# Column numbers and two row blocks of the first half on GpSimd, and twenty products whose result is not read

### What is the reference?

```python
sx, ix = jax.lax.top_k(sim[0], TOPK)
sy, iy = jax.lax.top_k(sim[1], TOPK)
all_scores = (sx[..., :, None] + sy[..., None, :]).reshape(b, n, H, TOPK * TOPK)
scores, pk = jax.lax.top_k(all_scores, TOPK)
indices = jnp.take_along_axis(all_indices, pk, axis=-1)
wd, wu = down_embed[indices], up_embed[indices]
h = gelu_new(jnp.einsum('bnd,bnhkd->bnhk', x, wd))
h = jax.nn.softmax(scores, axis=-1) * h
out = jnp.einsum('bnhk,bnhkd->bnd', h, wu)
```

### Which lines change?

GpSimd computes the column numbers of the first half (three operations in place of VectorE's two) and row blocks 11 and 12 of its X, after the low parts of the weights; VectorE keeps 11 blocks. TensorE runs 20 products of 128 by 512 columns in 16 bit ahead of the expert products, on the zero-padded number tile, into a bank that the expert products then overwrite, and waits for GpSimd's rows too.

```diff
+        POOL_ROWS = 2
+        RUN_UP = 20
...
                 slots(0)
+                pe.wait_ge(slot_split, 1)
+                for n in range(RUN_UP):
+                    pe.matmul(bank[0], ident_h[:, :], eprod[:, 0, 0:4, :, :].rearrange("p n c k -> p (n c k)"), start=True, stop=True)
                 pe.wait_ge(built, 1)
                 pe.wait_ge(act_rows, 1)
+                pe.wait_ge(pool_rows, 1)
...
+                def first_columns():
+
+                    scaled_row = gap[:, 0, :, :].rearrange("p c k -> p (c k)")
+                    pool.wait_ge(rows_done, 1)
+                    chain.wait(chain.done(pool.tensor_scalar(scaled_row, rowid[:, 0, :, 0], -float(LO), None, ALU.mult)))
+                    chain.wait(chain.done(pool.tensor_tensor(colid[:, 0, :, 0], scaled_row, slot[:, 0, 1, :], ALU.add)))
+                    pool.tensor_scalar(colid[:, 0, :, 1], colid[:, 0, :, 0], 1.0, None, ALU.subtract).then_inc(cols_done, 1)
+
+                def first_rows():
+
+                    pool.wait_ge(rows_done, 2)
+                    for i in range(RS - ACT_ROWS[0] - POOL_ROWS, RS - ACT_ROWS[0]):
+                        ins = pool.tensor_scalar(X[:, 0, :, i, :], rowid[:, 0, :, :], float(RC * i), None, ALU.is_equal)
+                    ins.then_inc(pool_rows, 1)
...
                 slot_weights(0)
+                first_columns()
                 low_parts(0)
+                first_rows()
                 pair_experts(2)
                 pair_sums(3)
...
                 def columns(m):
 
-                    dve.wait_ge(rows_done, 2 * m + 1)
-                    chain.wait(chain.done(dve.scalar_tensor_tensor(out=colid[:, m, :, 0], in0=rowid[:, m, :, 0], scalar=-float(LO),
-                                                                   in1=slot[:, m, 1, :], op0=ALU.mult, op1=ALU.add)))
-                    chain.wait(chain.done(dve.tensor_scalar(colid[:, m, :, 1], colid[:, m, :, 0], 1.0, None, ALU.subtract)))
+                    if m == 0:
+                        dve.wait_ge(cols_done, 1)
+                    else:
...
                     for t in ROW_BLOCKS[m]:
-                        for i in range(RS - ACT_ROWS[m]):
+                        for i in range(RS - ACT_ROWS[m] - (POOL_ROWS if m == 0 else 0)):
                             ins = dve.tensor_scalar(X[:, m, t, i, :], rowid[:, m, t, :], float(RC * i), None, ALU.is_equal)
```

More of the change, by code:

```diff
@@ L255, in build @@
         found, paired = sem("found"), sem("paired")
-        act_rows = sem("act_rows")
+        act_rows, pool_rows, cols_done = sem("act_rows"), sem("pool_rows"), sem("cols_done")
         row_step = sem("row_step")
@@ L1225, in columns @@
                 def columns(m):
-                    dve.wait_ge(rows_done, 2 * m + 1)
-                    chain.wait(chain.done(dve.scalar_tensor_tensor(out=colid[:, m, :, 0], in0=rowid[:, m, :, 0], scalar=-float(LO),
-                                                                   in1=slot[:, m, 1, :], op0=ALU.mult, op1=ALU.add)))
-                    chain.wait(chain.done(dve.tensor_scalar(colid[:, m, :, 1], colid[:, m, :, 0], 1.0, None, ALU.subtract)))
+                    if m == 0:
+                        dve.wait_ge(cols_done, 1)
+                    else:
+                        dve.wait_ge(rows_done, 2 * m + 1)
+                        chain.wait(chain.done(dve.scalar_tensor_tensor(out=colid[:, m, :, 0], in0=rowid[:, m, :, 0], scalar=-float(LO),
+                                                                       in1=slot[:, m, 1, :], op0=ALU.mult, op1=ALU.add)))
+                        chain.wait(chain.done(dve.tensor_scalar(colid[:, m, :, 1], colid[:, m, :, 0], 1.0, None, ALU.subtract)))
                     for i in range(CS):
```

### What did one profiled run look like?

How to read it: one execution, slowest core, us unless ns; L and a number is a source line. 1 busy time by engine, 2 the same in 40 slices (tenths; PEclk the granted TensorE clock), 3 DMA queues, 4 the chain that set the end, 5 groups by cost and what they waited for, 6 DMA issues and landing times.

```text
span 133.8 us, 3255 instructions; the slowest of 8 cores (132.7 to 133.8 us)
## 1 busy us (share of the span) xinstructions
PE 107.2 (80%) x1070; PEld 89.9 (67%) x1070; DVE 113.9 (85%) x643; ACT 77.4 (58%) x176; POOL 68.1 (51%) x119
## 2 busy tenths in 40 slices
PE   5999997979999999999999996070003997879891
PEld 5988886778988989678988442050003996747890
DVE  1879899999997898973874999999999999999830
ACT  4069524586885967876165353809991114999501
POOL 4416786999899896873290875551006231200000
PEclk9999999999999999999999999965555589999999
DMA  4499899970000000000000000000000000000011
GB/s 128 134 261 294 287 339 329 321 264 7 5 2 0 0 0 7 0 0 0 0 5 0 2 0 0 2 0 0 2 0 0 7 5 0 0 0 5 5 39 39
DMA packets 3472, 8.34 MB, mean 62 GB/s; under 512 B 512, under 2 KB 1024, under 8 KB 3072
## 3 DMA queue, kind: packets, MB, share of 16 engines
q1 hardware_dynamic: 3312, 8.11, 19.2%
q10 hardware_dynamic: 144, 0.03, 0.1%
HBM read 7.88 MB, written 0.26 MB: 61 GB/s over the span
## 4 chain that ended last, share of the span: by engine, by line
PE 50%; DVE 30%; ACT 12%; POOL 3%; issue 2%; POOLq 0%; DVEq 0%; ACTq 0%
PE pair_bank L322 7%; DVE bidx L1185 6%; PE pair_bank L559 5%; PE low_bank L383 5%; PE out_bank L370 4%; PE low_bank L394 3%; DVE X L1250 3%; ACT distance L774 3%; PE out_bank L371 3%; ACT X L779 3%; PE out_bank L582 3%; DVE posu L1200 3%; PE mid_bank L559 3%; DVE best L1178 3%; DVE st L1000 3%; DVE eprod L1219 2%
## 5 line engine op out<-in xcount | busy, mean ns | idle before, releaser
L559 PE MATMUL pair_bank<-Yw,X 128*128 128x48 f16 (+2 forms) x256 | 8.7, 198 | 12.0 <-DVE X L1250 12.0
L559 PEld LDWEIGHTS pair_bank<-Yw,X 128*128 128x128 f16 x256 | 8.5, 106 | 12.4 <-DVE X L1250 12.3
L322 PE MATMUL pair_bank<-wc,xT_sb 128*128 128x256 f32 x64 | 16.4, 381 | 0.0
L834 POOL TENSOR_TENSOR rs<-ve,half_pow 128x4 f32<-128x4 f32 (+2 forms) x12 | 14.5, 1207 | 3.4 <-ACT ve L625 1.9
L636 ACT ACTIVATE scaled<-pair_bank,rs 128x256 f32<-128x256 f32 x31 | 12.6, 473 | 6.0 <-PE pair_bank L322 5.2
L1000 DVE BATCH_NORM_STATS2 st<-x_sb 128x6 f32<-128x128 f32 x60 | 13.5, 278 | 0.2
L370 PE MATMUL out_bank<-out_w_sb,gcos 128*128 128x128 f32 x60 | 12.2, 285 | 1.8 <-POOL gcos L885 1.8
L646 ACT ACTIVATE xn<-x_sb,sh,rs 128x128 f32<-128x128 f32 x30 | 12.3, 486 | 2.3 <-POOL sh L838 2.3
L885 POOL TENSOR_TENSOR gcos<-state,table 128x256 f32<-128x256 f32 x16 | 11.4, 729 | 2.5 <-DVE state L1083 1.8
L322 PEld LDWEIGHTS pair_bank<-wc,xT_sb 128*128 128x128 f32 x64 | 11.0, 190 | 1.1 <-ACT wc L667 0.2
L370 PEld LDWEIGHTS out_bank<-out_w_sb,gcos 128*128 128x128 f32 x60 | 9.1, 191 | 3.8 <-POOL gcos L885 3.6
(11 more groups left out here) (229 smaller groups left out, 288.9 us busy)
## 6 DMA issues: line engine op xcount, KB each, us to landing
x_sb<-x SPq DMA_DIRECT2D x8, 256.0 KB, 8.1
xT_sb<-xT SPq DMA_DIRECT2D x8, 256.0 KB, 9.1
key_sb<-key_w SPq DMA_DIRECT2D x1, 1296.0 KB, 14.0
wq_sb<-query_w SPq DMA_DIRECT2D x1, 1024.0 KB, 16.1
expert_sb<-expert_w SPq DMA_DIRECT2D x1, 1024.0 KB, 18.1
out_dram<-bias SPq DMA_DIRECT2D x2, 128.0 KB, 2.0
out_w_sb<-out_w SPq DMA_DIRECT2D x1, 128.0 KB, 6.1
w_in<-in_w SPq DMA_DIRECT2D x1, 96.0 KB, 2.7
```

What stands on the lines that cost most here:

```text
L322: m = pe.matmul(spec_p[c], xT_sb[:, g, c * P:(c + 1) * P], wc[:, :], start=True, stop=True)
L559: ins = pe.matmul(o[:, 0:w], hot(m, b * TB + t), Yt[:, first:first + w], start=(h == 0), stop=(h == 1))
L834: ins = pool.tensor_tensor(rs[:, k, c], ve[:, k, c], half_pow[:, c], ALU.pow)
```

### What were the times without the change?

| | |
|---|---|
| median of 3 runs | 135.52 us (135.5 to 135.96) |
| the profiled execution | 135.61 us, span of the slowest core 133.8 us (cores 132.7 to 133.8) |
| VectorE busy | 113.9 us (85%) |
| TensorE matmul busy | 107.2 us (80%) |
| ScalarE busy | 77.4 us (58%) |
| GpSimd busy | 68.1 us (51%) |
| chain that ended last | PE 50%, DVE 30%, ACT 12%, POOL 3% |
| GpSimd's memset of 128x5120 f16 (L945) | 4.36 us |
| granted TensorE clock, core 5, 88 to 98 us and 104 to 107 us | 0.50 and 0.50 |
| the same, core 0, 104 to 107 us | 0.86 |
| idle time of TensorE before its first expert product (L559) | 11.97 us |

### Did it help?

Slower: a run takes 0.85% more time than it did.

The kernel after takes 136.78 us (median of 6 runs, 136.51 to 136.93) against 135.63 us: 1.15 us longer, a ratio of 1.0085 with a 95% interval of 1.0073 to 1.0098. The profiled span of its slowest core is 135.1 us (cores 134.0 to 135.1).

The account below looks back on a forecast made before the run. VectorE was taken to bound the kernel until 102.38 us, then nearly level with TensorE. TensorE ending the number products 0.3 to 1 us later, with VectorE 1.2 us ahead but waiting, gave 136.1 us, range 134.3 to 137.8.

Parts of the forecast that it names:

- VectorE is saved 1.2 us on the path: First half: column numbers, 0.29 + 0.25 us, and two of 13 row operations, 2 x 0.34 us, leave VectorE.
- VectorE holds GpSimd back, so that a block waits until VectorE ends X: First half's X: at least one of GpSimd's two row blocks is held until VectorE ends X at 101.2 us.
- a block takes 1.3 to 2 us: GpSimd's 1024-element row block, estimated at 1.3 to 2 us from a memset's rate and one small tensor_scalar.
- TensorE then starts near 104 us, 1.6 us later: Start of TensorE's expert products, put near 104 us, 1.6 us later than before, behind GpSimd's held rows.
- VectorE is 1.2 us ahead and TensorE ends the numbers last: Second half: VectorE runs 1.2 us ahead; TensorE ends the number products 0.3 to 1 us later than before.
- the 20 products may raise the clock and lose it again: Ahead of TensorE's 256 products: full clock makes them 1.3 us shorter; if it falls, TensorE is 1.5 us or more later.
- The strongest way to the other side: GpSimd's rows, done by 101.2 us beside VectorE, win 1.2 us and some clock, to 134.2 us; any faster outcome: 0.29.

### Why the direction was right and its reason was not

The main cause of the measured 1.15 us is that VectorE stands still beside GpSimd's two row blocks. With nothing taken from VectorE and the two blocks only added (and a third later, beside the searches), the kernel took 137.91 us against 135.53, and VectorE's operations up to the end of X were 2.44 us longer in sum; with GpSimd's rows taken out of the change and all else kept, it took 134.82 us, faster than before. The sum for the change, up to the end of X, is: columns off VectorE, with the short hold by the low parts, 11.76 - 12.31 = -0.55 us; two of 13 row blocks off it, 2 x 0.34 = -0.68 us; one Y operation held, 2.19 - 1.36 = +0.83 us; the second Yw held, 2.06 - 1.22 = +0.84 us; and 11 blocks of X in 4.64 us where 4.44 - 0.68 would be 3.76, +0.88 us, of which 0.6 is one block held by GpSimd's second block and 0.28 are four blocks slowed by GpSimd's number operations behind it. That is +1.3 us, and the end of X moved from +12.31 to +13.65 us behind the first slot numbers. The second half's slot numbers moved by 1.02 to 1.35 us from core to core, 1.24 on the mean; the stretch behind them was 0.2 us shorter on the mean, and no run says by what.

Point by point:

- That VectorE is saved 1.2 us on the path: right as a term. The rows of before, 0.29 + 0.25 us and 2 x 0.34 us, came off as read; with the columns alone on GpSimd and the 20 products kept, X ended 0.55 us earlier.
- That VectorE holds GpSimd back, so that a block waits until VectorE ends X: wrong, and this is the step that failed. It took one row of before, a GpSimd operation of 1.68 us that is otherwise 0.25, as the only way that the two engines hinder each other, and put VectorE's own loss at nothing. Here VectorE was the one that stood still, for 2.55 us in sum (2.27 beside the blocks, 0.28 beside the number operations), while GpSimd's blocks took 2.78 and 2.89 us, against 2.77 us beside the searches. (With the blocks only added, the first, which began beside VectorE's column operations, was held by 0.5 us, to 3.28.) The order in which the operations begin doesn't tell the two cases apart: the operation of 1.68 us had begun ahead of four of VectorE's row blocks and stood behind them all, and in the kernel after, the same operation came into the same row and took 0.39 us. What decides it stays open. A sign of the other way was in the trace of before: in the second half VectorE's second column operation took 0.55 us where it takes 0.24 in the first, and ended just behind GpSimd's low parts, which had begun ahead of it:

```profile
...
L1230 DVE TENSOR_SCALAR colid<-colid x2: 241/393/545, 94.1 to 114.6; 128x128 f16<-128x128 f16 x2
...
114.14 0.85 POOL L942 TENSOR_TENSOR wlo<-slot,whi 128x256 f16<-128x256 f32 x1 [1.76 <-ACT slot L759]
...
```

- That a block takes 1.3 to 2 us: too low, it is 2.77 us alone. The rate of a memset, 4.36 us for 5120 elements that are only written, does not carry over to an operation that also reads and compares. In this kernel the error cost nothing, as both blocks were done 3.9 us before TensorE could start.
- That TensorE then starts near 104 us, 1.6 us later: the number was near (104.44 us, on a core that was 0.66 us late from the start, so 1.35 us later than before), for the wrong reason. It waited for VectorE's X, not for GpSimd's rows.
- That VectorE is 1.2 us ahead and TensorE ends the numbers last: wrong. VectorE was 1.2 to 1.35 us behind, and the 20 number products waited for its last operands on every core. So the forecast total, 136.1 us for a measured 136.78, came near by luck: a loss of like size, on another engine.
- That the 20 products may raise the clock and lose it again: right, and worth nothing here. In the profiled core the granted clock was 1.00 (2.4 GHz) from 98 to 104 us and 0.52 from 104 to 107, after 5.09 us without a product. Added alone to the kernel before they gave a ratio of 0.9990 (0.9977 to 1.0004). There two of the eight cores kept the clock at 1.00 and ran the 256 expert products in 6.63 and 6.75 us, where the kernel before takes 7.60 to 8.75, and still began the second half's slot numbers no earlier than its quickest cores do (+22.10 us): where VectorE's numbers come last, as on five of the eight cores before, a shorter row of expert products wins nothing.
- The strongest way to the other side, that the rows slip in beside VectorE's work and win 1.2 us: GpSimd's rows did slip in, in time, and that is what cost VectorE some 2.5 us.

The Trainium skill, page "SBUF — State Buffer", section "Who interferes with whom", says that VectorE's second SBUF ports are GpSimd's only ones, that `tensor_scalar` can run in a mode that takes both and then contends with GpSimd, that an operation with two SBUF inputs contends with a GpSimd operation that reads SBUF, and that whoever issues first gets the pair while the other blocks. The traces agree on who is held: tensor_scalar and a tensor_tensor from SBUF were, the searches beside the 2.77 us block were not. They differ on how long. The page says that the pair is held for the whole instruction; here a GpSimd block lasted 2.78 us and held one VectorE operation for 0.85 us, and within the same block five further Y operations took 0.27 us each, and the first Yw, which began in it, its usual 1.23 us. Nor do the start times in the profile say who waits, as the GpSimd operation of 1.68 us shows, which stood behind four VectorE operations that began after it. The measurement decides.

### What carries over to other kernels?

In this kernel, work moved from VectorE to GpSimd was free beside VectorE's searches and not beside its elementwise 16-bit work from SBUF. Before moving a piece, look in the trace for both outcomes, GpSimd held and VectorE held, and charge the critical engine with the hold; here moving away 0.34 us of work per block cost 1.2 to 1.3 us of standing still per block. Move the parts of such a change one by one: the columns beside the searches, together with the 20 products (by themselves worth nothing that could be measured), won 0.5%, and the rows beside Y, Yw and X lost more than that again. The columns without the 20 products were not run.

### What did the runs show of the hardware that was not expected?

Two GpSimd blocks of 1024 elements held VectorE three times, once in the first block and twice around the second, for 0.6 to 0.85 us each, and never for a block's whole 2.8 us. Here are the first block and the one stretched Y operation, and then the second block and the stretched operation of X, from narrow stretches of the timeline of the kernel after:

```profile
...
94.74 2.78 POOL L958 TENSOR_SCALAR X<-rowid 128x1024 f16<-128x1024 f16 x1
94.79 1.12 DVE L1258 TENSOR_SCALAR Y<-colid 128x256 f16<-128x256 f16 x1
...
97.58 2.89 POOL L958 TENSOR_SCALAR X<-rowid 128x1024 f16<-128x1024 f16 x1
99.74 1.01 DVE L1276 TENSOR_SCALAR X<-rowid 128x1024 f16<-128x1024 f16 x1
...
```

The five Y operations behind the stretched one took 0.27 us each while GpSimd's block went on until 97.5 us, and the first Yw took the same 1.23 us as before. So the holds lie near the ends of a block: three operations, this Y, the second Yw and, with the blocks only added, VectorE's second column operation, were next in line within 0.3 us of the start of a block, and the operation of X ended 0.28 us behind the end of the second block. The end of the first block, beside the first Yw, held nothing. No run varied where an operation meets a block, so this stays a reading of the traces. GpSimd took 2.77 us for 1024 16-bit elements compared with a constant, 2.7 ns for each, against 0.34 us on VectorE and 1.13 us for one of ScalarE's two passes.
